# Attention layers: q of the second tile behind the k-v products, one denominator product per tile, a third product in place of GpSimd's sum

## What was changed

In each of the four layers: q of tile 1 (TensorE) moves from ahead of the k-v product to behind it, and its gelus (ScalarE) move behind hF. GpSimd's kr0 = kc + ks of tile 0 goes; TensorE multiplies kc and ks of tile 0 by v in two products. The 16 denominators of each tile get a product pair of their own, tile 0's just ahead of the first output product, tile 1's between the two tiles' outputs and in another bank (that of the k-v product, in columns beyond it); before, one product with 32 columns and two with 16 filled both tiles' denominators. VectorE takes the inverse per tile: z0 ahead of the rotation of q's tile 1, z1 ahead of tile 1's division. TensorE waits for z1 before it goes on to the next layer's weights.

```diff
@@ -113,6 +113,12 @@
     return [(f"{n}{t}", 1) for n, t in order((*before, "stats", "aggr"))] + [(f"{n}{t}", 1) for t in range(T) for n in ends]
 
 
+def ahead_of(name, new, steps):
+
+    at = steps.index((name, 1))
+    return [*steps[:at], (new, 1), *steps[at:]]
+
+
 def handed_pe(i):
 
     return [*([("sumT", T), ("kv", T)] if i < L else []), ("hT", T)]
@@ -242,7 +248,6 @@
         qc = sb("qc", [P, N])
         qs = sb("qs", [P, N])
         kmh = sb("kmh", [P, HEADS])
-        kr0 = sb("kr0", [P, D])
         kvm = sb("kvm", [P, D])
         z = sb("z", [P, T * HEADS])
 
@@ -297,14 +302,15 @@
         conv_vec = Steps(sem("conv_vec"), ("tap1", TAPS), ("q_bias", 1), ("tap2", len(VEC2)), ("both", 1),
                          *norm_steps(before=("sum",), ends=("apply", "k"), order=staggered))
         conv_pool = Steps(sem("conv_pool"), ("tap1", TAPS - 1), ("tap2", len(pool2) - 1), ("rstd", T))
-        att_pe = [Steps(sem(f"att_pe{i}"), ("q0", 1), ("kmean", 1), ("q1", 1), ("kvm", 1), ("den", 1), ("o0", 1), ("h_t0", 1), ("o1", 1),
-                        ("h_t1", 1), *handed_pe(i + 1)) for i in range(L)]
-        att_act = [Steps(sem(f"att_act{i}"), ("q0", 1), ("qsw0", 1), ("q1", 1), ("qsw1", 1), ("hF", 1),
+        att_pe = [Steps(sem(f"att_pe{i}"), ("q0", 1), ("kmean", 1), ("kvm", 1), ("q1", 1), ("den0", 1), ("o0", 1), ("h_t0", 1), ("den1", 1),
+                        ("o1", 1), ("h_t1", 1), *handed_pe(i + 1)) for i in range(L)]
+        att_act = [Steps(sem(f"att_act{i}"), ("q0", 1), ("qsw0", 1), ("hF", 1), ("q1", 1), ("qsw1", 1),
                          *handed_act(i + 1)) for i in range(L)]
         att_vec = [Steps(sem(f"att_vec{i}"), ("turned0", 2), ("v0", 1), ("v1", 1), ("turned1", 2), ("kmh", 1), ("kmh_eps", 1),
-                         ("q0", 2), ("kvm", 1), ("q1", 2), ("z", 1), *norm_steps(before=("oz", "sum"), order=staggered,
-                                                           ends=("apply", "k") if i + 1 < L else ("apply",))) for i in range(L)]
-        att_pool = [Steps(sem(f"att_pool{i}"), ("kr0", 1), ("rstd", T)) for i in range(L)]
+                         ("q0", 2), ("kvm", 1), ("z0", 1), ("q1", 2),
+                         *ahead_of("oz1", "z1", norm_steps(before=("oz", "sum"), order=staggered,
+                                                           ends=("apply", "k") if i + 1 < L else ("apply",)))) for i in range(L)]
+        att_pool = [Steps(sem(f"att_pool{i}"), ("rstd", T)) for i in range(L)]
         ffn_pe = Steps(sem("ffn_pe"), ("up", T * FC), ("down", T), ("T", T))
         ffn_act = Steps(sem("ffn_act"), ("gelu", T * FC))
 
@@ -398,7 +404,7 @@
         conv_bank, c2_bank, vec_bank, x2_vec_bank = [bank[5], bank[0]], bank[6:8], bank[1], bank[7][:, 0:N + 2 * PAD]
         kv_bank, q_bank, small_bank, kvm_bank = bank[0:2], [bank[2], bank[7]], bank[5], bank[6]
         o_bank, h_bank = q_bank, turn_bank
-        kmean, den = small_bank[:, 0:1], small_bank[:, 32:32 + T * HEADS]
+        kmean, den = small_bank[:, 0:1], [small_bank[:, 32:32 + HEADS], kvm_bank[:, 2 * D:2 * D + HEADS]]
         up1_bank, down_bank = [bank[i] for i in (0, 1, 2, 7, 4, 3)], bank[5:7]
         tgate_bank, tup_bank = [bank[i] for i in (0, 1, 5, 3)], [bank[i] for i in (2, 7, 6, 4)]
         h1_bank, h2_bank, ty_bank = [bank[i] for i in (0, 2, 1, 7)], [bank[i] for i in (5, 6, 3, 4)], [bank[0], bank[2]]
@@ -646,36 +652,42 @@
                 m, act, vec, pool = att_pe[i], att_act[i], att_vec[i], att_pool[i]
                 was_act = att_act[i - 1] if i else conv_act
                 pe.wait_ge(q_scaled, i + 1)
-                for t in range(T):
-                    pe.wait_ge(was_act.sem, was_act.after(f"k{t}"))
-                    mm = nc.tensor.matmul(kmean, kg[:, t, :], mean_of[:, 0:1], start=(t == 0), stop=(t == T - 1))
-                    if t == T - 1:
-                        mm.then_inc(m.sem, 1)
+                def query(t):
+
                     pe.wait_ge(was_act.sem, was_act.after(f"nF{t}"))
                     for n in range(2):
                         mm = nc.tensor.matmul(q_bank[t][:, tile(n)], q_w[:, i, tile(n)], nF[:, tile(t)], start=True, stop=True)
                     mm.then_inc(m.sem, 1)
 
-                pe.wait_ge(pool.sem, pool.after("kr0"))
+                def denominator(t):
+
+                    nc.tensor.matmul(den[t], c21[:], kmh_eps[:], start=True, stop=False)
+                    pe.wait_ge(act.sem, act.after(f"q{t}"))
+                    nc.tensor.matmul(den[t], qg[:, tile(t)], kmh[:], start=False, stop=True).then_inc(m.sem, 1)
+
+                pe.wait_ge(was_act.sem, was_act.after("k0"))
+                nc.tensor.matmul(kmean, kg[:, 0, :], mean_of[:, 0:1], start=True, stop=False)
+                query(0)
+                pe.wait_ge(was_act.sem, was_act.after("k1"))
+                nc.tensor.matmul(kmean, kg[:, 1, :], mean_of[:, 0:1], start=False, stop=True).then_inc(m.sem, 1)
+
                 pe.wait_ge(vec.sem, vec.after("v0"))
-                nc.tensor.matmul(kvm_bank[:, 0:D], kr0[:], kv_p[:, 0, D:2 * D], start=True, stop=False)
+                nc.tensor.matmul(kvm_bank[:, 0:D], kc[:, 0, :], kv_p[:, 0, D:2 * D], start=True, stop=False)
+                nc.tensor.matmul(kvm_bank[:, 0:D], ks[:, 0, :], kv_p[:, 0, D:2 * D], start=False, stop=False)
                 pe.wait_ge(vec.sem, vec.after("v1"))
                 pe.wait_ge(vec.sem, vec.after("turned1", 0))
                 nc.tensor.matmul(kvm_bank[:, 0:D], kc[:, 1, :], kv_p[:, 1, D:2 * D], start=False, stop=False)
                 pe.wait_ge(vec.sem, vec.after("turned1", 1))
                 nc.tensor.matmul(kvm_bank[:, 0:D], ks[:, 1, :], kv_p[:, 1, D:2 * D], start=False, stop=True).then_inc(m.sem, 1)
+                query(1)
 
                 pe.wait_ge(set_pool.sem, set_pool.after("c21"))
                 pe.wait_ge(vec.sem, vec.after("kmh_eps"))
-                nc.tensor.matmul(den.rearrange("p (t h) -> p t h", t=T), c21[:], kmh_eps[:].unsqueeze(1).to_broadcast([P, T, HEADS]),
-                                 start=True, stop=False)
-                for t in range(T):
-                    pe.wait_ge(act.sem, act.after(f"q{t}"))
-                    mm = nc.tensor.matmul(den[:, t * HEADS:(t + 1) * HEADS], qg[:, tile(t)], kmh[:], start=False, stop=(t == T - 1))
-                mm.then_inc(m.sem, 1)
-
+                denominator(0)
                 pe.wait_ge(vec.sem, vec.after("kvm"))
                 for t in range(T):
+                    if t == 1:
+                        denominator(1)
                     pe.wait_ge(vec.sem, vec.after(f"q{t}", 1))
                     nc.tensor.matmul(o_bank[t][:, 0:D], qc[:, tile(t)], kvm[:], start=True, stop=False)
                     nc.tensor.matmul(o_bank[t][:, 0:D], qs[:, tile(t)], kvm[:], start=False, stop=True).then_inc(m.sem, 1)
@@ -683,6 +695,7 @@
                     pe.wait_ge(act.sem, act.after("hF"))
                     nc.tensor.transpose(h_bank[t][:, tile(t)], hF[:, tile(t)], ident).then_inc(m.sem, 1)
 
+                pe.wait_ge(vec.sem, vec.after("z1"))
                 if i + 2 < L:
                     kv_weights(i + 2)
                     early_kv(i + 1, m, act, vec, lambda: kv_biases(i + 2))
@@ -692,7 +705,6 @@
                 else:
                     stay_warm(kvm_bank, 6)
 
-                    pe.wait_ge(vec.sem, vec.after("z"))
                     pe.wait_ge(tern_hi, 1)
                     for t in range(T):
                         mm = nc.tensor.matmul(down_bank[t][:, 0:D], blank[:, 0:P], blank[:, 0:D], start=True, stop=True)
@@ -933,14 +945,17 @@
             for i in range(L):
                 m, pe = att_act[i], att_pe[i]
                 was_act = att_act[i - 1] if i else conv_act
-                for t in range(T):
+                def query_gelus(t):
+
                     act.wait_ge(pe.sem, pe.after(f"q{t}"))
                     for n, dst in enumerate((qg, qsg)):
                         nc.scalar.activation(dst[:, tile(t)], q_bank[t][:, tile(n)], ACT.Gelu,
                                              bias=q_bias[:, n * L + i:n * L + i + 1]).then_inc(m.sem, 1)
 
+                query_gelus(0)
                 act.wait_ge(was_act.sem, was_act.after(f"nF{T - 1}"))
                 nc.scalar.activation(hF[:], nF[:], ACT.Identity, scale=col("gain", i), bias=col("shift", i)).then_inc(m.sem, 1)
+                query_gelus(1)
                 split_tern(i + 1)
                 handed(i + 1, m, pe, att_vec[i])
 
@@ -1257,14 +1272,20 @@
 
                 dve.wait_ge(pe.sem, pe.after("kvm"))
                 nc.vector.tensor_tensor(kvm[:], kvm_bank[:, 0:D], late[:, LATE["headmask"]], ALU.mult).then_inc(m.sem, 1)
+                def inverted(t):
+
+                    dve.wait_ge(pe.sem, pe.after(f"den{t}"))
+                    nc.vector.reciprocal(z[:, t * HEADS:(t + 1) * HEADS], den[t]).then_inc(m.sem, 1)
+
+                inverted(0)
                 turned_q(1, 0)
                 turned_q(1, 1)
```

(8 more changed lines are left out.)

## The computation

```python
def linear_attention(x, Wq, bq, Wk, bk, Wv, bv, g, bb):
    b, n, c = x.shape                      # n = 256 tokens, c = 128, NH = 16 heads
    hd = c // NH
    q = gelu(x @ Wq + bq) + 0.21
    k = gelu(x @ Wk + bk) + 0.21
    v = x @ Wv + bv
    q_r = rope(q)                          # x * cos + (x with its pairs swapped) * sin
    k_r = rope(k)
    to_h = lambda t: t.reshape(b, n, NH, hd).transpose(0, 2, 1, 3)
    q, k, v, q_r, k_r = map(to_h, (q, k, v, q_r, k_r))
    kmean = jnp.mean(k, axis=2, keepdims=True)
    z = 1.0 / (jnp.einsum('bhnd,bhmd->bhnm', q, kmean) + 1e-06)
    kv = jnp.einsum('bhnd,bhne->bhde', k_r, v) / n
    out = jnp.einsum('bhnd,bhde->bhne', q_r, kv) * z
    out = out.transpose(0, 2, 1, 3).reshape(b, n, c)
    return layernorm(out + x, g, bb)

for i in range(4):
    h = linear_attention(h, Wq[i], bq[i], Wk[i], bk[i], Wv[i], bv[i], g[i], bb[i])
```

## Where the time went without the edit

| What | Before |
|---|---|
| time, median of 3 | 122.16 us (122.16 to 122.22) |
| profiled execution, its own time | 122.31 us |
| its span on the slowest core | 120.4 us (cores 119.2 to 120.4) |
| granted TensorE clock, mean of a core | 0.994 to 1.0 |
| TensorE matmuls busy | 112.8 us, 94% |
| VectorE busy | 87.7 us, 73% |
| ScalarE busy | 75.1 us, 62% |
| GpSimd busy | 40.9 us, 34% |
| share of TensorE in the chain that ended last | 83% |

### One profiled run, no edit

The page is one execution under the profiler, slowest core; times in us unless marked ns, Lnnn a source line. Parts: engine busy times, 40 slices in busy tenths (PEclk is TensorE's granted clock), DMA queues, the critical chain, the costliest instruction groups (busy, mean ns, idle before and its releaser), DMA issues.

```text
span 120.4 us, 2595 instructions; the slowest of 8 cores (119.2 to 120.4 us)
## 1 busy us (share of the span) xinstructions
PE 112.8 (94%) x874; PEld 106.9 (89%) x874; DVE 87.7 (73%) x299; ACT 75.1 (62%) x190; POOL 40.9 (34%) x67
## 2 busy tenths in 40 slices
PE   6997899999999999989998999999998997999970
PEld 6996899999999999979995979899897996999970
DVE  2047577444899799968858989898988896999132
ACT  4234884967757699758983857576573913873320
POOL 7052468727459360024745131130503060000011
PEclk9999999999999999999999999999999999999998
DMA  3899999984799994000000000000000000000001
GB/s 108 167 304 301 312 336 343 293 255 177 220 378 356 314 329 155 0 0 3 0 8 0 3 0 0 0 5 0 3 0 0 5 0 0 0 0 5 0 0 44
DMA packets 2895, 13.32 MB, mean 111 GB/s; under 512 B 321, under 2 KB 1089, under 8 KB 2498
## 3 DMA queue, kind: packets, MB, share of 16 engines
q1 hardware_dynamic: 2882, 13.15, 34.6%
HBM read 13.02 MB, written 0.13 MB: 109 GB/s over the span
## 4 chain that ended last, share of the span: by engine, by line
PE 83%; DVE 7%; POOL 3%; issue 2%; ACT 1%; POOLq 1%
PE bank L485 12%; PE bank L374 10%; PE bank L379 10%; PE bank L375 10%; PE bank L384 4%; PE bank L621 4%; PE bank L656 4%; PE bank L368 3%; PE bank L593 3%; PE bank L629 3%; POOL rs L362 2%; PE bank L680 2%; PE bank L710 2%; PE bank L681 1%; PE bank L581 1%
## 5 line engine op out<-in xcount | busy, mean ns | idle before, releaser
L362 POOL TENSOR_TENSOR rs<-mv,minus_half 128x1 f32<-128x1 f32 (+1 forms) x18 | 10.2, 577 | 51.2 <-DVE mv L338 51.2
L1388 POOL TENSOR_TENSOR w1lo<-expert,w1hi 128x512 fp32r<-128x512 f32 x14 | 17.9, 1294 | 12.7 <-ACT w1hi L785 12.7
L1142 DVE SCALAR_TENSOR_TENSOR p<-bank,router,g 128x256 f32<-128x256 f32 x32 | 15.3, 477 | 8.7 <-ACT g L855 6.5
L855 ACT ACTIVATE g<-bank,router 128x256 f32<-128x256 f32 x32 | 15.1, 473 | 8.5 <-PE bank L379 7.7
L374 PE MATMUL bank<-x1hi,w1hi 128*128 128x256 f32 x60 | 19.5, 325 | 0.0
L485 PE MATMUL bank<-expert,p 128*128 128x128 f32 x128 | 19.4, 275 | 0.0
L379 PE MATMUL bank<-x1lo,w1hi 128*128 128x256 f32 x64 | 17.5, 281 | 0.0
L485 PEld LDWEIGHTS bank<-expert,p 128*128 128x128 f32 x128 | 16.9, 190 | 0.4 <-ACT bank L822 0.2
L375 PE MATMUL bank<-x1hi,w1lo 128*128 128x256 f32 x60 | 16.7, 279 | 0.0
L384 PE MATMUL bank<-mean_of 128*128 128x128 f32 (+1 forms) x94 | 13.9, 291 | 1.0 <-POOL st L1368 1.0
L384 PEld LDWEIGHTS bank<-mean_of 128*128 128x128 f32 x94 | 12.9, 208 | 1.2 <-POOL st L1368 1.0
(11 more groups left out here) (219 smaller groups left out, 281.7 us busy)
## 6 DMA issues: line engine op xcount, KB each, us to landing
expert<-in_expert SPq DMA_DIRECT2D x6, 768.0 KB, 9.2
tern<-in_tern SPq DMA_DIRECT2D x1, 2816.0 KB, 19.3
att_w<-in_att_w SPq DMA_DIRECT2D x1, 1536.0 KB, 9.5
late<-in_late SPq DMA_DIRECT2D x1, 1087.5 KB, 16.4
expert<-in_expert SPq DMA_DIRECT2D x2, 512.0 KB, 7.8
expert<-in_expert SPq DMA_DIRECT2D x2, 256.0 KB, 9.3
e_b<-in_e_b SPq DMA_DIRECT2D x1, 384.0 KB, 10.8
router<-in_router SPq DMA_DIRECT2D x1, 233.0 KB, 7.0
```

Of the source, the lines that this page charges most:

```text
L362: nc.gpsimd.tensor_tensor(rs[:, t:t + n], mv[:, 1, t:t + n], minus_half[:, 0:n], ALU.pow).then_inc(steps.sem, 1)
L855: nc.scalar.activation(g[:, s % 2, :], gate_bank[s % 2][:, 0:N], ACT.Gelu_apprx_tanh, bias=router[:, at:at + 1]).then_inc(moe_gelu, 1)
L1142: nc.vector.scalar_tensor_tensor(out=p[:, e % 2, j, :], in0=up_bank[s % 2][:, 0:N], scalar=router[:, at:at + 1], in1=g[:, s % 2, :], op0=A ...
L1388: nc.gpsimd.tensor_tensor(w1lo[:, e % W1SETS, half], expert[:, e % SLOTS, EXPERT["w1"]][:, half], w1hi[:, e % W1SETS, half].bitcast(F32), ...
```

## Measured

Change in run time: +1.6%.

The changed kernel takes 124.21 us (median of 4 runs, 123.96 to 124.52) against 122.19 us for the kernel before (median of 4, 122.16 to 122.46). The ratio is 1.0161, with a 95% interval of 1.0145 to 1.0176: 1.8 to 2.2 us slower.

What follows compares the result with a forecast made beforehand. TensorE was taken to set the pace in the attention layers; two added products a layer, 0.44 us, made 1.78 us in all over the 122.19 us before, with nothing back from GpSimd: 123.9 us, range 123.3 to 124.6.

Steps and rivals of the forecast that it cites:

- two more products in each attention layer: Attention layers on TensorE: ks of tile 0 by v and a second constant term add 0.44 us a layer, 1.78 us in all.
- GpSimd's sum: GpSimd in the attention layers: removing 0.46 us of work gives nothing back, since L661, which needs it, starts without a wait.
- A small product costs as much as one with 128 columns: TensorE's chain in a layer: a product costs the same however few columns, 0.111 us an instruction, 0.22 us a product.
- the wait for z1: TensorE waiting for the inverse of tile 1's denominators: costs at most some hundredths.
- The tail: Behind the last output product: VectorE's norm and TensorE's work, side by side, come 0.44 us later together and absorb nothing.
- tile 0's earlier output: Tail of a layer: earlier outputs of tile 0 don't help, since VectorE takes tile 0's statistics behind tile 1's division.
- Moving q of tile 1: Attention layers: no change in TensorE's work; gelus and rotation ready about 0.3 us before tile 1's output products want them.
- The rival in the prediction: Between layers' steps: added products fill TensorE gaps, norm latency paces and shortens 0.1 us a layer, 121.8 us; chance of faster 0.07.

## Looking back

### Why the prediction was right

The prediction said 123.9 us, in a range of 123.3 to 124.6; 124.21 us was measured, 2.0 us above the kernel before.

**The main cause: two more products in each attention layer, in a stretch where TensorE has no gap.** The change multiplies tile 0's two k summands by v separately, where GpSimd had added them up, and makes the constant term of the denominators once per tile. The prediction put 0.22 us on each product, 1.78 us in all (4 x 0.445 us; the 4 x 0.44 that it writes gives 1.76). In the kernel before, TensorE loads the weights of 32 instructions in 3.57 us, from those of q's first product (73.04 us) to the first load behind the outputs (76.61), 0.112 us each: there is no gap that an added product could fill. Two dead products (nobody reads their results) added in that stretch of each layer of the kernel before, its order untouched, made it 1.0148 times as long (1.0119 to 1.0178), 1.8 us, and lengthened a layer from 6.56 to 7.01 us in the trace. That is nearly all of the loss of 2.0 us.

**The new order and the products do not add up.** The new order alone (q of tile 1 behind the k-v product, each tile's denominators finished and inverted just around its output) with as many products as before took 123.61 us, 1.3 us more than the kernel before, by waits for GpSimd's sum and for q's rotation. With the two products put in as well, the denominators still in one bank, it took 124.08 us, 1.7 us more than the kernel before, and its layer 7.01 us, no longer than with the dead products in the old order. In the new order the products stand where TensorE would otherwise wait, so they cost 0.5 us there, not 1.8.

**A small product costs as much as one with 128 columns.** The prediction took 0.111 us an instruction, with 16 columns as with 128, and the trace after keeps it at a granted clock of 1.00: from the weights of q's tile 0 (73.40 us) to the last turn of the outputs (77.31) 35 loads follow each other at 0.111 to 0.112 us. The Trainium skill, in "TensorE: Matmul & The Clock Gate", section "LDWEIGHTS (loading the stationary operand)", has a load take P / 1.2 ns for P columns of weights; for 128 columns an estimate by it is 107 ns. The trace agrees to 4 ns up to 128 moved columns. "The same however few columns" does not reach further up: the product behind the outputs that moves 256 columns took 0.43 us for its two instructions in the chain of the kernel before, not 0.22:

```profile
76.72 0.60 PE L576 MATMUL bank<-expert,centred 128*128 128x256 f32 x2
```

**The step that missed: the wait for z1, the inverse of tile 1's denominators.** The prediction let it cost "at most some hundredths". It cost 0.10 us behind three of the four layers, 0.3 us in all: VectorE ended this inverse at 77.47 us, and TensorE loaded its next weights at 77.52, 0.10 us late. With the second denominators in the first ones' bank and this wait gone, a layer took 7.01 us instead of 7.11, and the ratio to the kernel before was 1.0138 instead of 1.0161. The estimate had not added up the queue in front of that inverse on VectorE: the inverse of tile 0's denominators, the rotation of q's tile 1 and two sums of tile 0. TensorE waits there because the products that follow write the bank that held tile 1's denominators, in the changed kernel the bank of the k-v product. The Trainium skill, in "PSUM — Partial Sum Buffer", section "PSUM bank collisions raise a hardware error", says that two engines must not touch one bank in the same partitions at once, even in different columns. No run here shows such a collision.

**The tail moved as a whole, as said, but its two paths are not separate.** The prediction held that VectorE's norm and TensorE's own work behind the outputs run side by side, both start from tile 1's output, end about 0.2 us apart and absorb nothing. From the end of tile 1's output turn to the next layer's first mean of k it is 79.57 - 76.88 = 2.69 us before and 80.47 - 77.69 = 2.78 after; with the wait for z1 gone it is 80.39 - 77.70 = 2.69 again. But TensorE's last work there, the turn of tile 1, waits for the norm. In the kernel before, VectorE ends the normalised tile 1 at 79.18 us, and the turn's weights (L368) are loaded at 79.24, 0.38 us after the load before them, where two instructions take 0.22:

```profile
78.86 0.30 PEld L384 LDWEIGHTS bank<-mean_of 128*128 128x128 f32 x2
79.24 0.14 PEld L368 LDWEIGHTS bank<-second,xhat 128*128 128x128 f32 x1
```

So the norm's latency does set the end of the tail, and TensorE has a gap of 0.16 us there. It absorbs nothing that stands ahead of the outputs, since VectorE divides tile 1 (76.88 us) before it takes tile 0's statistics (77.09), and tile 0's earlier output brought nothing. TensorE's path is nearly as long as the norm's: in the changed kernel VectorE takes up the next layer's k 0.35 us after it starts to normalise tile 0 (79.48 against 79.13), and 0.26 us with the wait for z1 gone (79.41 against 79.15). That is how a late TensorE lengthens a tail that ends with VectorE.

**GpSimd's sum: right for the old order, not for the new one.** The prediction said that removing it gives nothing back, since its product started without a wait. In the old order q of tile 1 stood in front of that product. In the new order it does not: with the sum put back into the changed kernel, the time was 124.26 us, since TensorE then waited as long for the sum as the saved product takes. So in the new order the third product costs no more than the sum that it replaces, and in the old order, as the dead products show, it would have cost its 0.22 us a layer.

**Moving q of tile 1: no change in TensorE's work, as said, but not neutral.** The prediction had q ready in time for tile 1's output. Its rotation was done 0.19 us before the output wanted it (76.67 against 76.86 us), where 0.3 had been estimated, so the change itself showed no wait there. What the move does depends on the rest. With q put ahead again in the changed kernel, TensorE waited 0.2 us a layer for VectorE's masking of the k-v product, and the kernel took 125.05 us. But the new order with no added product and no wait for z1 still took 123.61 us, 1.3 us above the kernel before on the same chip; in the second layer the chain shows 0.21 us of waiting for GpSimd's sum and 0.08 us for q's rotation, of 0.32 us that the layer is longer. In the old order q of tile 1 covers GpSimd's sum, and both tiles' denominators cover the masking; none of the reordered kernels tried here came down to its time.

**What stays open.** The denominators split per tile in the old order, with GpSimd's sum and one constant product, was not run. The rival in the prediction, that gaps of TensorE would take the added products in because the norm sets the pace, is refuted by the dead products for the stretch in which the change adds them. Whether a product put behind the outputs, where TensorE waits for the norm, would be cheaper was not run either.

### What to carry to other kernels

When an engine's instructions follow each other at a constant step through a stretch, each instruction added there is paid in full however small it is, unless it comes in place of a wait, and each removed one pays only as far as what it stood in front of is ready. So before moving a block of work, list which latencies of other engines it covers where it stands, and which it would cover in the new place. Look for the engine's waits in the weight loads as well as in the chain, since a piece of the chain can hold one. For a new wait, add up all that the engine waited for has to do ahead of it, in its own order.

### What the runs showed of the hardware

- Removing a product gained less than it holds in both cases tried: 0.14 of 0.22 us a layer for the constant product, nothing for the third product of the k-v sum (with the wait for z1 and both constant products in place, and without). Adding two such products to the kernel before cost 0.45 us a layer, all of it.
- At a granted clock of 1.00 float32 products with 1 to 128 moved columns and new weights stepped at 0.111 us an instruction; two instructions with 256 moved columns took 0.43 us, 0.22 each.
- A sum of GpSimd on 128x128 elements took 0.46 us, and from VectorE's second summand, which ends at 73.89 us, to the product's first instruction at 74.57 it was 0.68 us. A third product in its place took 0.22 us, which in the new order came to the same.
